# The last convolution tap of B and C in a Mamba-2 scan, split between ScalarE and GpSimd

### What is the reference?

```python
# x: (8, 1024, 128); D_CONV = 4, 32 heads of 8, state 128
zxbcdt = xn @ in_proj_w
z, xBC, dt = ...
y = b
for k in range(4):
    y = y + xp[:, k:k + Ln, :] * w[:, k]      # xp is xBC, padded by 3 steps in front
xBC = silu(y)
x_ssm, Bm, Cm = ...
for each step t:
    hst = hst * dA_t[:, :, None, None] + dBx_t[..., None] * B_t[:, None, None, :]
    y_t = einsum('bhpn,bn->bhp', hst, C_t)
y = (y + D_skip * xh) * silu(z)
y = y * rsqrt(mean(y ** 2) + 1e-5) * rms_w @ out_proj_w
```

### Which lines change?

For B and C (m = 2 and 3), ScalarE multiplies the last tap from PSUM into a new buffer `s_last`, GpSimd adds it to `s_cv` behind its other work of the iteration, and VectorE does taps 1 and 2 alone, waiting for ScalarE's product before tap 1. The semaphore that frees the PSUM buffer (`s_tap[3]`) now comes from GpSimd's add for these two groups.

```diff
@@ -564,6 +564,7 @@
                 return st.enter_context(nc.psum_tensor(name, shape, F32))
             cv = sbt("s_cv", [P, 2, 4, W])
             bs = sbt("s_bs", [P, 2, W])
+            last = sbt("s_last", [P, 2, 2, W])
             cs = sbt("s_cs", [P, 3, W])
             xt = sbt("s_xt", [P, 2, WI])
             bt = sbt("s_bt", [P, 2, W])
@@ -593,6 +594,7 @@
                  "y2", "pz", "zs", "yg", "sq", "pyt", "yt", "po", "o"))
             s_u, s_tap0, s_tap1, s_tap2, s_tap3 = ([sem(f"s_{n}{m}") for m in range(4)] for n in ("u", "ta", "tb", "tc", "td"))
             s_tap = [s_tap0, s_tap1, s_tap2, s_tap3]
+            s_last = [sem("s_last2"), sem("s_last3")]
             s_far, s_ext, s_inv, s_all, s_row = (sem("s_" + n) for n in ("far", "ext", "inv", "all", "row"))
             s_xf, s_mr, s_mm = (sem("s_" + n) for n in ("xfirst", "mr", "mm"))
             block = st.enter_context(nc.Block())
@@ -661,7 +663,14 @@
                 g.wait_ge(s_mr, 1)
                 g.tensor_scalar(minus_m[:, :], mr[:, :], -1.0, None, ALU.mult).then_inc(s_mm, 1)
                 g.wait_ge(s_z0, 1)
-                staged([(1, carry_a), (1, scale), (3, gated), (1, skip)])
+
+                def add_last(m):
+                    def stage(p):
+                        need(g, s_tap[2][m], p)
+                        need(g, s_last[m - 2], p)
+                        g.tensor_tensor(cv[:, p % 2, m, :], cv[:, p % 2, m, :], last[:, p % 2, m - 2, :], ALU.add).then_inc(s_tap[3][m], 1)
+                    return stage
+                staged([(1, carry_a), (1, scale), (3, gated), (1, skip), (0, add_last(2)), (0, add_last(3))])
 
             @block.tensor
             def _(pe):
@@ -770,6 +779,14 @@
                                      bias=tap_b[:, m:m + 1], scale=tap_w[:, m, 0:1]).then_inc(s_tap[0][m], 1)
                     return stage
 
+                def last_tap(m):
+                    def stage(p):
+                        need(a, s_tap[3][m], p, 2)
+                        need(a, s_u[m], p)
+                        a.activation(by_tile(last[:, p % 2, m - 2, :]), columns(m)[:, :, TAPS - 1:TAPS - 1 + P], ACT.Copy,
+                                     scale=tap_w[:, m, TAPS - 1:TAPS]).then_inc(s_last[m - 2], 1)
+                    return stage
+
                 def silu_b(p):
                     need(a, s_tap[3][2], p)
                     need(a, s_pg, p, 2)
@@ -824,14 +841,16 @@
                         t = 2 * q + i
                         a.activation(res[:, q, i, :], x_first[:, t, :], ACT.Identity, bias=minus_m[:, t:t + 1], scale=rstd[:, t:t + 1])
                 staged([(0, first_tap(0)), (0, first_tap(1)), (1, silu_b), (1, silu_c), (5, projected), (1, silu_x), (0, first_tap(2)),
-                        (0, first_tap(3)), (1, silu_bt), (4, turned), (4, squares), (2, silu_z), (2, residual_first)])
+                        (0, last_tap(2)), (0, first_tap(3)), (0, last_tap(3)), (1, silu_bt), (4, turned), (4, squares), (2, silu_z), (2, residual_first)])
 
             @block.vector
             def _(v):
                 def taps(m0):
                     def stage(p):
-                        for tap in range(1, TAPS):
+                        for tap in range(1, TAPS if m0 == 0 else TAPS - 1):
                             for m in (m0, m0 + 1):
+                                if m0 and tap == 1:
+                                    need(v, s_last[m - 2], p)
                                 need(v, s_tap[tap - 1][m], p)
                                 v.scalar_tensor_tensor(out=by_tile(cv[:, p % 2, m, :]), in0=columns(m)[:, :, tap:tap + P],
                                                        scalar=tap_w[:, m, tap:tap + 1], in1=by_tile(cv[:, p % 2, m, :]),
```

### Where does the old version spend its time?

The page is one execution under the profiler, slowest core; times in us unless marked ns, Lnnn a source line. Parts: engine busy times, 40 slices in busy tenths (PEclk is TensorE's granted clock), DMA queues, the critical chain, the costliest instruction groups (busy, mean ns, idle before and its releaser), DMA issues. The chain is left out here.

```text
span 903.4 us, 14173 instructions
## 1 busy us (share of the span) xinstructions
PE 675.3 (75%) x3646; PEld 480.8 (53%) x3646; DVE 606.7 (67%) x2110; ACT 492.8 (55%) x1207; POOL 474.9 (53%) x631
## 2 busy tenths in 40 slices
PE   7556999999999997899999721146698878879000
PEld 3324677777777775698999611123354444445000
DVE  7755999999999993799999867797111111111285
ACT  4764566666766665687887315434343433324175
POOL 7502566766766765234443340000767777776684
PEclk8875999999999999999999855555799998999555
DMA  8930000000000000600000004000322221221493
GB/s 213 398 117 1 0 2 1 1 1 2 1 1 1 1 2 1 187 1 2 2 0 0 1 7 183 0 0 3 96 67 73 72 75 49 73 73 42 159 325 102
DMA packets 50406, 52.84 MB, mean 58 GB/s; under 512 B 7576, under 2 KB 39624, under 8 KB 50080
## 3 DMA queue, kind: packets, MB, share of 16 engines
q1 hardware_dynamic: 44496, 41.62, 14.3%
q0 software_dynamic: 5120, 10.37, 4.3%
q10 hardware_dynamic: 720, 0.05, 0.1%
HBM read 28.04 MB, written 24.18 MB: 58 GB/s over the span
## 5 line engine op out<-in xcount | busy, mean ns | idle before, releaser
L836 DVE SCALAR_TENSOR_TENSOR s_cv<-s_pU,tap_w,s_cv 128x256 f32<-128x256 f32 x384 | 159.6, 477 | 20.1 <-ACT s_cv L769 19.6
L1809 POOL DMA_INDIRECT arena<-token_rows,token_of x80 | 81.2, 1014 | 118.3 <-issue 117.7
L1932 DVE TENSOR_TENSOR arena<-e_pB,e_gate 128x384 f32<-128x384 f32 (+2 forms) x24 | 14.5, 603 | 122.7 <-PE e_pB L1868 122.7
L1817 POOL DMA_INDIRECT choice_rows<-arena,choice_of x80 | 79.6, 995 | 31.0 <-issue 22.0
L1883 ACT ACTIVATE e_h<-e_pH,e_bcols 128x384 f32<-128x384 f32 (+2 forms) x96 | 58.7, 617 | 63.6 <-PE e_pH L1852 61.1
L642 POOL TENSOR_TENSOR s_xa<-s_xt,arena 128x512 f32<-128x512 f32 x32 | 34.4, 1075 | 103.3 <-ACT s_xt L787 103.3
L674 PE MATMUL s_pU<-arena,w_in 128*128 128x262 f32 x256 | 72.3, 407 | 11.8 <-DVE s_cv L836 8.4
L769 ACT ACTIVATE s_cv<-s_pU,tap_b,tap_w 128x256 f32<-128x256 f32 x128 | 65.7, 561 | 27.7 <-PE s_pU L674 27.1
L1852 PE MATMUL e_pH<-e_xgT,e_w 128*128 128x384 f32 (+2 forms) x192 | 80.6, 568 | 0.0
L1860 PE MATMUL e_pO<-e_h,e_w 128*128 128x384 f32 (+2 forms) x192 | 72.7, 522 | 0.4 <-ACT e_oT L1890 0.4
L1315 PE MATMUL m_pM<-w_m,m_h 128*128 128x128 f32 x512 | 62.5, 275 | 0.0
(11 more groups left out here) (289 smaller groups left out, 1876.1 us busy)
## 6 DMA issues: line engine op xcount, KB each, us to landing
choice_rows<-zrow SPq DMA_DIRECT2D x16, 512.0 KB, 7.2
arena<-choice_rows SPq DMA_DIRECT2D x28, 256.0 KB, 5.1
token_rows<-arena SPq DMA_DIRECT2D x8, 520.0 KB, 5.8
n_x<-in_L_attn_x_dram SPq DMA_DIRECT2D x8, 512.0 KB, 7.3
arena<-in_L_attn_x_dram SPq DMA_DIRECT2D x8, 512.0 KB, 4.7
e_w<-in_L_ffn_W_dram SPq DMA_DIRECT2D x16, 256.0 KB, 3.0
out_dram<-arena SPq DMA_DIRECT2D x14, 256.0 KB, 2.8
decay_rows<-arena SPq DMA_DIRECT2D x2, 1024.0 KB, 4.8
```

The costliest lines, as they stand in the source:

```text
L836: v.scalar_tensor_tensor(out=by_tile(cv[:, p % 2, m, :]), in0=columns(m)[:, :, tap:tap + P], scalar=tap_w[:, m, tap:tap + 1], in1=by_tile( ...
L1809: g.indirect_dma_start(xg[:, n % RING, i, :], None, table, bass.IndirectOffsetOnAxis(ap=token_of[:, c:c + 1], axis=0), bounds_check=TOKENS ...
L1817: g.indirect_dma_start(choice, bass.IndirectOffsetOnAxis(ap=choice_of[:, c:c + 1], axis=0), yo[:, n % RING, i, :], None, bounds_check=2 * ...
```

### How fast was the old version?

| what | value |
|---|---|
| time, median of 3 runs | 905.99 us (904.55 to 909.25) |
| profiled execution, its own time | 905.07 us |
| its span in the trace | 903.4 us |
| VectorE (DVE) busy | 606.7 us, 67% |
| GpSimd (POOL) busy | 474.9 us, 53% |
| ScalarE (ACT) busy | 492.8 us, 55% |
| TensorE (PE) busy | 675.3 us, 75% |
| 150 to 200 us, inside the scan: DVE, ACT, POOL busy | 47.66, 33.84, 32.82 of 50 us |

### What was expected?

It took VectorE to pace the scan at 8.46 us a pair before, and GpSimd's adds to close a 10.6 us ring after: 2.1 us more over about 30 pairs, +63 us, so 969 us, range 946 to 986.

### Did it help?

New time over old: 1.0666, so slower.

The kernel with the change takes 966.33 us, median of 8 runs (964.36 to 968.34), against 906.13 us (904.55 to 909.25, 8 runs) for the kernel before. The ratio is 1.0666, with a 95% interval of 1.0648 to 1.0683: 60 us slower. The profiled execution took 964.59 us, and its span is 962.9 us.

A forecast was written before the change was run, and what follows sets the result against it.

The forecast's parts named there:

- The ring: In the scan: GpSimd's adds close a loop of 6.09 + 3.04 + 1.42 = 10.55 us, about 10.6 with hand-offs.
- About 30 turns: In the scan: the pairs that pay 10.6 - 8.46 = 2.1 us each, +63 us; the first pairs lack gated.
- priced at 701 from another stage: GpSimd's 128x256 add in the scan: 701 ns, taken from such adds elsewhere in this kernel.
- the 1.40 us of the sum: GpSimd's two adds in the scan, added to 4.69 us from scale to skip's end: project(1) begins 6.09 us after scale.
- the 3.04 estimated by halving a group of loads: TensorE in the scan, second projection to turn_x: 3.41 us less about half the 0.74 us projection group.
- the pace of 8.46 us: Time per pair in the scan before the change, 26 pairs in 220 us, said to be set by VectorE.
- its rival of 876 us: In the scan: adds come early enough to leave VectorE the limit, 32 x 0.95 = 30 us go; chance of faster 0.03.
- VectorE's saved time turned into waiting: In the scan: the 0.95 us a pair that VectorE saves by two fewer taps becomes waiting.
- the room: ScalarE in the scan: it has time for two more reads at 561 ns a pair.

### Why was the prediction right in its sum, and where it was not?

**The main cause, right.** The prediction said that GpSimd's two adds stand behind its four other operations, that the next pair's projections on TensorE must wait for them, and that this closes a ring through projection, transpose, ScalarE's silu_x and back to GpSimd. That is the main cause of the 60 us. The waits show it: TensorE's projections waited for the adds 48 times in 24 turns of the scan. Two runs confirm it. With nothing changed but what the projections wait for (the last readers of the PSUM buffer, no longer GpSimd's adds) the kernel took 905.95 us against 966.33, so the whole loss was gone. With only the adds moved ahead of one GpSimd operation (skip, 1.03 us) it took 936.52 us.

**The size, right within 6%.** The ring was put at 10.6 us a turn and measured 10.48 us (6.10 from scale, the GpSimd multiply that opens a turn, to the second projection, 2.96 from there to the transposes on TensorE, 1.42 back to scale). About 30 turns were to pay 2.1 us, 63 us; over 31 turns the growth averaged 1.91 us, and the scan grew by 59.2 us. The adds were 725 ns each, priced at 701 from another stage, but the two together spanned the 1.40 us of the sum. TensorE's share was 0.08 us shorter than the 3.04 estimated by halving a group of loads.

**VectorE as the limit, wrong.** The prediction said that VectorE sets the pace of 8.46 us, from its 9.8 us of idle time in 220, and its rival of 876 us rested on that. But in those 220 us of the kernel before, the listed waits of the other engines name VectorE once, for 0.3 us, while TensorE's matmuls were busy 49.96 of 50 us. With the projections released by the last readers and the adds moved ahead of skip as well, the adds were early, as the rival asked. TensorE was busy 50.00 of 50 us, VectorE 42.65 instead of 47.28, and the kernel took 906.05 us, the time of before and not 876. This test is not clean, as VectorE's new waits ate what it was spared (next paragraph). TensorE's list of work is the likeliest limit of the scan, as its regular waits name no other engine but ScalarE, for 0.22 us a turn; that is argued from the waits and not shown, since no run here shortened TensorE's work. Its weight loads also stand still 1.4 us a turn where the trace names no cause. The forecast of the loss didn't suffer by this step, as it took from it only the pace of 8.46 us, which was counted from the trace.

**VectorE's saved time turned into waiting, right, and there was one more wait.** It was idle 3.0 us a turn ahead of its taps. 1.9 us of it was spent on ScalarE's first tap, which the ring held up. The other 1.1 us waited for ScalarE's products. That wait was still 1.06 us a turn in the two kernels at 906 us that have the products: more than the 0.95 us that two taps of 477 ns save. The prediction had given ScalarE the room, with 561 ns for a product that took 473, and left this hand-over out.

**Contention, none in the change.** VectorE's taps took 477 ns before and 479 ns after, with two more GpSimd operations a turn. They read one operand from PSUM and one from SBUF. The Trainium skill, "SBUF — State Buffer", section "Who interferes with whom", states that a VectorE instruction with at most one SBUF input, outside the 2-port modes, doesn't contend with GpSimd; the traces agree. The granted clock was 1.00 from 150 to 350 us both before and after, and there the turn had grown in full, from 8.5 to 10.5 us, so the longer turn isn't the clock's doing.

### What carries over to other kernels?

Before work moves to an engine with idle time, look at what its result releases and what stands ahead of it in that engine's list; GpSimd was idle a third of the scan, but its idle time came after the ring had passed through it. When an operation is split off the chain that reads a shared buffer, release the buffer at its last reader, not at the last step of the arithmetic. A busy share of 95% alone doesn't make an engine the limit: before an operation is taken from it, look whether the other engines ever wait for it, and what new wait the hand-over brings.

### What did the hardware show that was not expected?

With the last tap multiplied by ScalarE and added by VectorE from two SBUF buffers, a 128x256 f32 add on VectorE took 415 ns at the least and 1296 at the most. The long ones overlapped an SBUF operation of GpSimd, its multiply called skip: in one turn the add began 0.25 us into skip, took 1.29 us, and ended 0.28 us behind it. Two of GpSimd's 128x512 multiplies, skip and carry_a, grew too, from a mean of 1.08 to 1.26 and 1.25 us, each begun while a VectorE add ran. Scale, which stood beside no such add, kept its 1.07 us. That cost was missing from the 929 us expected of that kernel, which took 948.74: a turn was to grow by 0.75 us and grew by 1.1, from 8.5 to 9.6. Of the 45 us by which its profiled execution was longer, 37 lay in the scan and some 5 in the MLP stage, where the granted clock of the first 20 us was 0.74 against 0.91 before; why is open. The Trainium skill, "SBUF — State Buffer", section "Who interferes with whom", states: "A DVE instruction with two SBUF inputs contends with a GpSimd instruction that reads SBUF", and calls the port pair that the two share an exclusive lock. The trace agrees in the main: the second add ended only once GpSimd's operation had. But it ended 0.28 us behind it, sooner than the 0.415 us of the shortest add; why is open.
